# A four-block transformer kernel: skip term taken out of the state-space pair loop, decay arguments as one product, input copies split

### What is the reference?

```python
a = exp(-exp(A_log) * dt);  phi = cumsum(dt) * rope_freqs
Bh = rope(rms(Braw) + B_bias, phi);  Ch = rope(rms(Craw) + C_bias, phi)
u = xh * dt
h = a_t * h + u_t * b_t;  y_t = h . c_t            # scan over tokens
y = SSD_SCALE * ys + D_param * xh                  # D_param * xh is the skip term
g = y * silu(z);  y = g * rsqrt(mean(g * g) + EPS) * norm_w @ W_out
```

### What does the change do?

1. The skip term leaves the pair loop. `add_direct` is gone; `add_carried` writes its sum into XW, which held chunk inputs that are no longer needed there. Behind the loop POOL multiplies XS by the skip weights in eight instructions (one per tile of 128 tokens), and DVE adds XW to XS in three (tiles 0 to 1, 2 to 3, 4 to 7), the third between gate 0 and gate 1. POOL's constants for the next attention wait for these sums.
2. The decay arguments become one matmul per half of the tokens. The pair's rows are no longer part of MV but are brought from DRAM by a DMA in each slot into rows 112 to 119 of `steps`, which now has two buffers; NL has constant ones there, set once on ACT by a copy of 32 partitions with 4096 elements each. SP issues this DMA (`decay_rows(n+2)`) behind `swap(n+2)`, after PE's decay arguments of pair n. SP's loop is written out for 30 pairs.
3. DVE's wait for the C sum of the pair before moves from ahead of the first product to ahead of the fourth, the one that writes PC2.
4. `inputs` is split. The copies by chunk stay behind the odd slots; those by token move behind the next even slot, and `outputs` waits for them by a semaphore of their own.

```diff
--- before.py
+++ after.py
...
         NL = arena.take(HEADS, Q, dt=BF16)
-        steps = arena.take(T, dt=BF16)
+        steps = arena.take(2, T, dt=BF16)
         FZ = arena.take(PAIRS, P, dt=BF16)
...
         ones_r = arena.take(512, dt=BF16, parts=96)
-        heads = arena.take(4, P, dt=BF16)
         loop_used = arena.used
...
         s_btc = sem("b_t_copied")
-        s_u = sem("inputs_ready")
+        s_u = sem("chunk_inputs_ready")
+        s_ui = sem("token_inputs_ready")
         s_zc = sem("chunk_sums_ready")
...
                 cum = parts_d[0:HEADS].rearrange("(i q) a t -> (q a) i t", q=8)
-                low = parts_d[HEADS:].rearrange("(i q) a t -> (q a) i t", q=8)
                 def load_rows(lo, hi, done):
...
                         sp.dma_start(MV[32 * q:32 * q + 32, lo:hi], cum[:, lo:hi]).then_inc(done, 16)
-                    sp.dma_start(MV[96:128, lo:hi], low[:, lo:hi]).then_inc(done, 16)
+
+                def decay_rows(n):
+
+                    sp.wait_ge(s_dp, at(b, n, 2))
+                    sp.dma_start(steps[112:120, n % 2, :],
+                                 parts_d[HEADS + 2 * n:HEADS + 2 * n + 2].rearrange("q a t -> (q a) t")
+                                 ).then_inc(s_da[n % 2], 16)
...
                 sp.wait_ge(s_lqs, (b + 1) * 16)
+                sp.wait_ge(s_kc, 1)
                 for a in range(3):
...
                                  ).then_inc(s_nl, 16)
+                decay_rows(0)
                 swap(1, 1)
+                decay_rows(1)
                 load_rows(1, 2, s_mv1)
-
-                def slots(it, last, first=False):
-                    for k in range(4):
-                        if not (last and k >= 2):
-                            swap(it * 4 + k + 2, k)
-                        if first and k < 3:
-                            load_rows(2 * k + 2, 2 * k + 4, s_mv)
-
-                slots(0, False, True)
-                with sp.Fori(1, LAST) as it:
-                    slots(it, False)
-                slots(LAST, True)
+                for n in range(PAIRS - 2):
+                    swap(n + 2, n)
+                    decay_rows(n + 2)
+                    if n < 3:
+                        load_rows(2 * n + 2, 2 * n + 4, s_mv)
...
+                pool.wait_ge(s_ui, (b + 1) * PAIRS)
+                for i in range(NT):
+                    nc.gpsimd.tensor_tensor(XS[:, i].rearrange("p (h d) -> p h d", d=HD),
+                                            XS[:, i].rearrange("p (h d) -> p h d", d=HD),
+                                            dpar[:].unsqueeze(2).to_broadcast([P, HEADS, HD]), ALU.mult).then_inc(s_sk, 1)
+
                 if b + 1 < NB:
-                    pool.wait_ge(s_yd, (b + 1) * PAIRS)
+                    pool.wait_ge(s_ya, (b + 1) * 3)
                     attention_constants()
...
                     act.wait_ge(s_zero, 2)
-                    nc.scalar.copy(steps[0:112], steps_f)
-                    nc.scalar.copy(heads, heads_f.rearrange("p (k c) -> p k c", k=4)).then_inc(s_kc, 1)
+                    nc.scalar.copy(NL[96:128].rearrange("p (r h) s -> p r h s", h=2),
+                                   heads_f[96:128].unsqueeze(1).unsqueeze(3).to_broadcast([32, PAIRS, 2, Q]))
+                    for r in range(2):
+                        last = nc.scalar.copy(steps[0:112, r], steps_f)
+                    last.then_inc(s_kc, 1)
                     act.drain()
...
-                def inputs(n, k):
-
-                    act.wait_ge(s_zc, at(b, n, 3))
+                def token_inputs(n, k):
+
                     act.wait_ge(s_yt, at(b, n, 3))
...
                             q, t = slice(64 * c, 64 * c + 64), slice(64 * h, 64 * h + 64)
-                            nc.scalar.copy(UI[t, 2 * m:2 * m + 2, c, h].rearrange("p r d t -> p t r d"), x[q, :, :, h])
+                            last = nc.scalar.copy(UI[t, 2 * m:2 * m + 2, c, h].rearrange("p r d t -> p t r d"), x[q, :, :, h])
+                    last.then_inc(s_ui, 2)
+
+                def chunk_inputs(n, k):
+
+                    act.wait_ge(s_zc, at(b, n, 3))
+                    m = k // 2 % 2
                     w = XW[:, :, bass.ds(n * 16, 32)].rearrange("p t (e d) -> p t e d", d=HD)
...
                         if k % 2 == 1 and not (last and k == 3):
-                            inputs(n + 1, k + 1)
+                            chunk_inputs(n + 1, k + 1)
+                        if k % 2 == 0 and not (first and k == 0):
+                            token_inputs(n, k)
...
                 act.wait_ge(s_prep, b + 1)
-                inputs(0, 0)
+                chunk_inputs(0, 0)
+                token_inputs(0, 0)
                 slots(0, True, False)
...
                     dve.wait_ge(s_bb, at(b, n, 1))
-                    dve.wait_ge(s_bc, at(b, n, 1))
                     g = lambda j: rows[:, j, bass.ds(n, 1)]
...
                     nc.vector.scalar_tensor_tensor(PC1[:, k % 2], XV[:, 2], g(2), T1[:, k % 2], ALU.add, ALU.mult)
+
+                    dve.wait_ge(s_bc, at(b, n, 1))
                     nc.vector.scalar_tensor_tensor(PC2, XV[:, 3], g(3), T2[:, k % 2], ALU.add, ALU.mult).then_inc(s_pm, 1)
...
                     dve.drain()
-                    nc.vector.tensor_tensor(YT, YT, y[:, 1], ALU.add)
-
-                def add_direct(n):
-
-                    own = XS[:, :, bass.ds(n * 16, 32)].rearrange("p t (e d) -> p t e d", d=HD)
-                    d = dpar[:, bass.ds(n * 2, 4)].unsqueeze(1).unsqueeze(3).to_broadcast([P, NT, 4, HD])
-                    nc.vector.tensor_tensor(own, own, d, ALU.mult)
-                    dve.drain()
-                    nc.vector.tensor_tensor(own, own, YT, ALU.add).then_inc(s_yd, 2)
+                    own = XW[:, :, bass.ds(n * 16, 32)].rearrange("p t (e d) -> p t e d", d=HD)
+                    nc.vector.tensor_tensor(own, YT, y[:, 1], ALU.add).then_inc(s_yd, 2)
...
                         rotated_c(n, k)
-                        if k % 2 == 1 and not (first and k == 1):
-                            add_direct(n - 3)
...
                 add_carried(PAIRS - 2)
-                add_direct(PAIRS - 2)
+
+                def skipped(lo, hi):
+
+                    dve.drain()
+                    dve.wait_ge(s_sk, b * NT + hi)
+                    nc.vector.tensor_tensor(XS[:, lo:hi], XS[:, lo:hi], XW[:, lo:hi], ALU.add).then_inc(s_ya, 1)
+                    dve.drain()
+
                 def gate(i):
...
                 arrived = b * BLOCKS * NT + 2 * NT
-                for i in range(6):
+                skipped(0, 2)
+                skipped(2, 4)
+                gate(0)
+                skipped(4, 8)
+                for i in range(1, 6):
                     gate(i)
...
                     pe.wait_ge(s_de, at(b, n, 1))
+                    pe.wait_ge(s_da[k % 2], b * PAIRS * 8 + (n - k % 2) * 8 + 16)
                     for half in range(2):
                         t = slice(half * 512, (half + 1) * 512)
-                        mm(PS[:, half, :], NL[0:112, bass.ds(n * 2, 2), :].rearrange("r h s -> r (h s)"), steps[0:112, t],
-                           start=True, stop=False)
-                        last = mm(PS[:, half, :], heads[:, k, :], flat(MV[:, bass.ds(it, 1), t]), start=False, stop=True)
+                        last = mm(PS[:, half, :], NL[0:120, bass.ds(n * 2, 2), :].rearrange("r h s -> r (h s)"),
+                                  steps[0:120, k % 2, t], start=True, stop=True)
                     last.then_inc(s_dp, 1)
...
                     pe.wait_ge(s_ss, at(b, n))
-                    pe.wait_ge(s_u, at(b, n))
+                    pe.wait_ge(s_ui, at(b, n))
...
         ], axis=0).astype(np.float32),
-        heads=np.stack([(r[:, None] >= 96) & ((r[:, None] - 96) // 8 == k) & (r[:, None] % 4 < 3)
-                        & (r[:, None] % 8 // 4 == r[None, :] // 64) for k in range(4)], axis=1
-                       ).reshape(P, 4 * P).astype(np.float32))
+        heads=((r[:, None] >= 112) & (r[:, None] % 4 < 3) & ((r[:, None] - 112) // 4 == np.arange(2)[None, :])).astype(np.float32))
...
```

More of the change, by code:

```diff
@@ L29 @@
 BLOCKS = 4
-ARENA = 43392
+ARENA = 43648
 C = 256
@@ L252, in build @@
         steps_f = arena.take(T)[0:112]
-        heads_f = arena.take(4 * P)
+        heads_f = arena.take(2)
         assert arena.used <= attention_used
@@ L440, in build @@
         s_mv = sem("rows_loaded")
+        s_da = [sem("decay_rows_loaded_0"), sem("decay_rows_loaded_1")]
         s_prep = sem("token_factors_ready")
@@ L462, in build @@
         s_yd = sem("pair_out_added")
+        s_sk = sem("skip_product_ready")
+        s_ya = sem("skip_product_added")
         s_zp = sem("gate_ready")
@@ L1916, in slots @@
                         if first and k == 1:
-                            pe.wait_ge(s_mv1, (b + 1) * 4 * 16)
+                            pe.wait_ge(s_mv1, (b + 1) * 3 * 16)
                         if k == 0:
@@ L1926, in _ @@
                 pe.wait_ge(s_kc, 1)
```

(4 more changed lines are left out.)

### What does the profiler show before the change?

How to read it: one execution, slowest core, us unless ns; L and a number is a source line. 1 busy time by engine, 2 the same in 40 slices (tenths; PEclk the granted TensorE clock), 3 DMA queues, 4 the chain that set the end, 5 groups by cost and what they waited for, 6 DMA issues and landing times. The chain is left out here.

```text
span 1534.7 us, 39681 instructions
## 1 busy us (share of the span) xinstructions
PE 1309.4 (85%) x15816; PEld 789.3 (51%) x15816; DVE 1108.2 (72%) x1823; ACT 903.4 (59%) x1527; POOL 436.9 (28%) x415
## 2 busy tenths in 40 slices
PE   5688888898889999998847889888987999999985
PEld 3533332345466677766535333323454776667763
DVE  4678881435789999996565678724266999999937
ACT  3524446544588888884417244574355888888741
POOL 4799940123032222222125000002211222222201
PEclk9678998899999999999967799999997999999997
DMA  5000001200442222221010000000005322222200
GB/s 170 1 2 3 1 1 37 97 13 14 75 107 57 55 60 63 55 56 39 5 55 1 30 2 2 2 1 28 1 35 99 89 56 55 55 58 64 45 1 28
DMA packets 37998, 62.04 MB, mean 40 GB/s; under 512 B 15472, under 2 KB 25456, under 8 KB 37376
## 3 DMA queue, kind: packets, MB, share of 16 engines
q1 hardware_dynamic: 37600, 58.44, 15.8%
q10 hardware_dynamic: 288, 2.10, 0.3%
HBM read 19.75 MB, written 7.01 MB: 17 GB/s over the span
## 5 line engine op out<-in xcount | busy, mean ns | idle before, releaser
L794 POOL TENSOR_TENSOR region<-region 128x1024 f32<-128x1024 f32 x64 | 155.2, 2425 | 483.7 <-DVE region L1381 483.7
L889 ACT ACTIVATE region<-PS 128x512 f32<-128x512 f32 x288 | 164.7, 597 | 132.2 <-PE PS L1656 90.4
L1198 DVE TENSOR_REDUCE region<-PS 128x1 f32<-128x512 f32 (+3 forms) x304 | 180.8, 653 | 68.4 <-PE PS L1609 43.4
L1606 PE MATMUL PS<-region 96*128 96x512 bf16 (+3 forms) x384 | 117.8, 359 | 24.6 <-DVE region L1198 16.9
L1843 PE MATMUL PS<-region 64*64 64x64 f32 x4096 | 136.5, 220 | 0.0
L1843 PEld LDWEIGHTS PS<-region 64*64 64x64 f32 x4096 | 127.7, 134 | 11.0 <-issue 11.0
L1656 PE MATMUL PS<-region 99*128 99x512 bf16 x288 | 113.7, 416 | 19.6 <-ACT region L889 18.7
L731 POOL TENSOR_TENSOR coef<-var,power 128x4 f32<-128x4 f32 (+2 forms) x16 | 16.2, 1012 | 339.5 <-DVEq L1115 339.5
L1005 ACT ACT_TABLE_LOAD x60 | 77.0, 1283 | 42.3 <-PE PS L1803 39.1
L1376 DVE SCALAR_TENSOR_TENSOR region<-region,rows 128x1024 f32<-128x1024 f32 x64 | 82.2, 1285 | 26.5 <-DMA region<-region 8.5
L1386 DVE TENSOR_TENSOR region<-region 128x1024 f32<-128x1024 f32 x64 | 96.4, 1506 | 0.0
(11 more groups left out here) (259 smaller groups left out, 2998.3 us busy)
## 6 DMA issues: line engine op xcount, KB each, us to landing
region<-region SPq DMA_DIRECT2D x256, 128.0 KB, 2.4
region<-parts_scratch SPq DMA_DIRECT2D x24, 128.0 KB, 2.6
X<-in_L_attn_x_dram SPq DMA_DIRECT2D x2, 1024.0 KB, 5.5
region<-in_L_ffn_factors_dram SPq DMA_DIRECT2D x2, 1024.0 KB, 6.8
out_dram<-X SPq DMA_DIRECT2D x4, 512.0 KB, 2.9
parts_scratch<-region SPq DMA_DIRECT2D x2, 768.0 KB, 3.8
w_in_s<-in_L_attn_W_in_dram SPq DMA_DIRECT2D x1, 1216.0 KB, 7.7
region<-in_L_ffn_W_fc_dram SPq DMA_DIRECT2D x1, 1024.0 KB, 6.0
```

The costliest lines, as they stand in the source:

```text
L794: nc.gpsimd.tensor_tensor(PB1[:, r], PB1[:, r], PB2, ALU.add).then_inc(s_bb, 1)
L889: nc.scalar.activation(PB[:, u % (2 * G0), :], PS[:, 2 + u % 2, :], ACT.Exp).then_inc(s_p, 1)
L1198: nc.vector.reduce_max(MB[:, h:h + nh, k0 // 4], src, AX).then_inc(s_smu, 1)
L1606: last = mm(o, QT[0:SPLIT, h + q, i * P:(i + 1) * P], KT[0:SPLIT, (h + q) // HPG, k0 * P:(k0 + nk) * P], start=True, stop=not diag, skip_g ...
```

### How fast was the old version?

| | |
|---|---|
| median of 3 runs | 1532.4 us (1531.54 to 1533.38) |
| profiled execution: its own time, its span | 1536.77 us, 1534.7 us |
| busy, share of the span | PE 85%, DVE 72%, ACT 59%, POOL 28% |
| mean granted TensorE clock | 0.922 |
| pair loop of batch 0 and of batch 1 | from 407 to 720 us, from 1158 to 1471 us |

### Faster or slower?

Run time went down by 1.2%.

The changed kernel takes 1515.3 us (median of 4 runs, 1509.0 to 1517.9) against 1532.9 for the kernel before (4 runs, 1531.5 to 1536.8): ratio 0.9876, 95% interval 0.9844 to 0.9908, 17.6 us less. The forecast was 1517.0. The profiled execution took 1517.93 us (span 1516.1), 18.8 less than that of before.

The account below looks back on a forecast made before the run. It took a PE-ACT chain through the table loads as the pair loop's bound, with DVE just below. Terms: -12.2 - 8.3 + 1.6 - 0.8 + 4.2 = -15.5 us, from 1532.4 to 1517; 8-in-10 range 1502 to 1529.

Parts of the forecast that it names:

- The k = 0 and 1 slots: Pair loop: halved decay matmuls on PE shorten both slots from 9.49 to 9.19 us, limited by ACT's second copy.
- The k = 2 slot: Pair loop: ACT's table load stands behind 0.87 us of copies, not 2.62, so 9.05 becomes 8.62 us.
- DVE's tie: Pair loop: DVE's pass falls 2.4 us, 36.6 to 34.2, which alone gives nothing but takes DVE out of the tie.
- The first pass: First pass of each batch: 0.64 us from a slot behind input copies and 0.44 from decay arguments, 1.1 a batch.
- The last pass and the gate: End of each batch: 3.05 us gained from copies, DVE's pace and last add_direct, less 0.8 for the third sum.
- no PE wait for L1398 over 1 us at the end: Sign in the last pass: PE's wait for DVE's scan, 1.56 us before, would stay below 1 us.
- The clock: Before the gate: a 0.9 us shorter wait may keep PE's clock up, worth 0 to 1.7, taken as 0.4 a batch.
- The lock: Batch end: DVE's sums may wait for POOL products on the shared port, up to 2.4 us each; left in the range.
- The attention: Batch 0's attention: ACT's constants between two exponentials hold PE up, +4.1 to 4.6 us, taken as 4.2.
- rival (c): SP's queue: a late row transfer or swap costs each slot; at 0.5 us in 60 slots 1547 us; chance 0.07.
- rival (b): Pair loop: no gain, since ACT's waits precede the load in all slots or transfers eat it; 1530.5 us; chance 0.2.
- rival (a): Pair loop: ACT's loads come free at k = 0 and 1 too, all slots 8.62 us; 1503 us; chance 0.12.

Follow-up runs that it names:

- experiment 1: Kernel before, with only the skip term moved out of the pair loop: 1530.0 us (0.9974 of the kernel before).
- experiment 7: Changed kernel with the sine's two waits in the other order, in the hardware loop only: 1503.2 us (0.9811 of the kernel before).
- experiment 8: Kernel before, with only the sine's two waits in the other order in the hardware loop: 1531.1 us (0.9982 of the kernel before).
- experiment 6: Changed kernel with each matmul of the decay arguments issued twice: 1526.3 us (0.9964 of the kernel before).
- experiment 5: Changed kernel with all six input copies together behind the odd slot again (part 4 undone): 1520.8 us (0.9921 of the kernel before).
- experiment 2: Changed kernel with the skip term back in the pair loop (part 1 undone): 1519.5 us (0.9906 of the kernel before).
- experiment 3: Changed kernel with the skip term back in the loop and the early C sum wait (parts 1 and 3 undone): 1534.6 us (0.9997 of the kernel before).
- experiment 9: Changed kernel with the decay arguments' constants made by POOL behind its ternary weights, not by ACT: 1509.7 us (0.9835 of the kernel before).
- experiment 11: Changed kernel with both the sine's waits in the other order and the constants made by POOL: 1493.3 us (0.9751 of the kernel before).
- experiment 10: Changed kernel with POOL's skip products started only behind the batch's last C sum: 1515.2 us (0.9882 of the kernel before).

### Why was the prediction right, point by point?

**The bound.** Right. PE, ACT and the table load set a pass, DVE stood just below (experiments 1, 7 and 8). **The k = 0 and 1 slots.** -0.30 each was said, 9.49 to 9.19 was measured, and experiment 6 gives it back. **The k = 2 slot.** 8.62 said, 8.61 measured, back at 9.05 in experiment 5; k = 3 unchanged. The twelve passes give 12.6 us where 12.2 was said (6.27 and 6.34 in the two batches, from `outputs` to `outputs`).

**DVE's tie.** DVE shows waits for L1867, L1883 or L1024 in three slots of four where I had said every slot. The direction was right, a size was off. Removing the early wait was put at 0.66 us a pass; experiments 2 and 3 differ by 0.9, since the wait also lengthens the gap at the loop's branch. It changes nothing in the sum. But DVE with the skip term and the late wait needs 35.6 us a pass (experiment 2) and not 36.5, so part 1 was not needed for the loop's gain, which I had not seen.

**The first pass.** 1.1 a batch was said. The three slots from outputs(0) on take 0.64 to 0.70 less, as said. From the last phases ahead of outputs(0) to outputs(0) itself it is 0.58 less in batch 0 (15.35 us before, 14.77 after) and 0.51 in batch 1, where 0.44 was said.

**The last pass and the gate.** 3.05 - 0.8 + 0.4 = 2.65 us a batch was said. From 681.01 to the first output product, 46.55 us before and 43.86 after: 2.69 (2.60 in batch 1). The copies gave 0.64 as said, the way to the gate 0.84 (0.9 said), and the third sum took 1.00 (0.8 said; 7.13 against 6.13 us from the gate to the first output product in experiment 3's first batch, at the same clock and with no such sum). What is left, DVE's pace and the clock, came out right together and not each by itself.

I put the second and the third slot down to DVE's pace, for 1.5. They gave 0.77 and 0.93. But before the change the third slot was not at DVE's pace, for DVE's scan waited in it for PE, which ran at a mean clock of 0.81:

```profile
707.02 0.69 DVE L1398 TENSOR_TENSOR_SCAN region<-region,PS 128x256 f32<-128x256 f32 x1 [0.33 <-PE PS L1859]
```

In experiment 8, batch 0, where the last pass has the same code and this slot is at full clock, it takes 8.53 us. So 0.4 of the 0.93 is DVE's pace and some 0.5 is the clock, an estimate from that one slot, and DVE's pace gave 1.1 to 1.2 in all. DVE still sets the third slot after the change: PE waits 1.45 us for L1420 at its end, and "no PE wait for L1398 over 1 us at the end" was a sign that failed.

**The clock: the step that failed.** I argued that a shorter wait before the gate may keep the clock up, for 0.4 a batch, and looked for a low clock only there. Before the change it was low in two places at the end of a batch, the third slot and the gate; after it, in one, the fourth slot. The gate gained 1.7 us, the third slot some 0.5, and the fourth lost 1.2 (7.50 to 8.69): about 1.0 net. So the clock gave some 0.6 more than was said and DVE's pace 0.3 to 0.4 less, and that they cancel is luck. The wait's length is not the reason either: with the same 1.01 us of wait the gate took 3.70 us in the changed kernel and 5.40 us in experiments 1, 7 (batch 0), 9 and 11. What decides the place of a fall stays open.

**The lock.** Put at 0 with up to 2.4 a batch as a bound. The C sum took 2.10 beside the first skip product and 1.22 without it (experiment 10), and from the first `outputs` to the first output product batch 0 took 283.3 us both ways, so it cost nothing. It is what the Trainium skill's page "SBUF — State Buffer" (section "SBUF: two separate sides") says of the shared port pair, that the later instruction waits for the whole of the earlier one: the C sum began at 696.83, 0.06 us behind a product of 1.08 us, and ended 1.08 us behind that product's end. The next product, begun at 697.81 while the C sum ran, took 2.06 us. The trace agrees.

**The attention.** 4.2 said; ACT's 1.89 us between the copy of `rows` and the next exponential became 6.05, 4.16 more. **SP.** `decay_rows` was put at 0, and no slot shows it: all are where PE and ACT put them, so rival (c) is out. Of rival (b) nothing came; rival (a) came only when the waits were changed (experiment 7), at its price.

The terms as measured are 12.6 us for the passes, 0.64 and 0.70 for the three slots, 0.58 and 0.51 for what lies ahead of them, 2.69 and 2.60 for the last pass and the gate, less 4.2 in the attention. They make -16.1; forecast -15.5, medians -17.6, profiled executions -18.8. In the profiled executions the attention ahead of the constants was 3.8 us quicker after than before (ACT's copy of `rows` starts at 258.40, before at 262.23). That is no effect of the change: in the eight profiled kernels that share the changed kernel's code up to this point the time runs from 256.8 to 263.5 us.

### What carries over to other kernels?

When two bounds lie within 0.5% of each other, the same edit is worth 2 or 12 us by what was done before it; read the slots of the loop, which repeat to 0.02 us, and not the total, to see which one gave. Look at what a wait stands in front of: a table load that needs none of the data should not stand behind it. Setup put on the engine that a stage waits for is paid in full, even once, while POOL had been idle beside it for 69 us.

### What did the runs show of the hardware?

The sine starts 1.30 us behind the start of its table load (529.52 and 530.82), with the load at 1.28, and 1.29 to 1.30 us wherever the phases are there. The Trainium skill's page "ScalarE: Activation LUTs" (section "What ACT_TABLE_LOAD costs") gives 1283 ns for the load and about 1380 ns more for a drain, 2.66 us a switch. The trace agrees on the load and shows no drain.

POOL's copy of 32 partitions x 4096 to bf16 took 3.60 us and that of 112 x 1024 1.04 us (experiment 9), just as long as ACT's in the changed kernel (3.60, and 1.04 for one).

The fall of PE's clock behind waits of about 1 us came once at the end of a batch in eleven of twelve cases with nearly equal code, at one of two places 10 us apart. What decides the place was not found; no run was made for it.
